# One function for u and for the gated z on ScalarE, between two table loads, and another order of feeds, scans and sums in the turns of the stack

## The diff under test

Before, ScalarE made the sigmoids of u and of z from an exponential, a logarithm and a second exponential, three functions of one table, and VectorE multiplied them in. Now ScalarE applies Silu to both and writes u and the gated z itself, between a load of the table that holds Silu and a load of the one with exponential and logarithm. The bias with its sign turned, which the expert layer before the stack prepared on GpSimd, is gone, as are the buffers of the sigmoids. VectorE, in another order: scan (u,1) ahead of feed (u,1,0), and the feeds (u,2,0) and (u,3,0) between the scans 3 and 4. TensorE, in another order: the sum of step 6 stands in the next turn ahead of center, add_out ahead of begin_y, project_x one sum earlier, and the spread of B one sum later.

```diff
@@ -808,8 +808,7 @@
         y_summed = marks("y_summed", steps)
 
         squared, var_logged, rooted = (marks(k, NORMS) for k in ("squared", "var_logged", "rooted"))
-        u_exped, u_logged, u_sig, z_exped, z_logged, z_sig, low_copied = (
-            marks(k, REST) for k in ("u_exped", "u_logged", "u_sig", "z_exped", "z_logged", "z_sig", "low_copied"))
+        low_copied = marks("low_copied", REST)
         magged, mag_exped, mag_logged, delta_copied = (marks(k, REST) for k in ("magged", "mag_exped", "mag_logged", "delta_copied"))
         du_copied = marks("du_copied", TURNS)
         decayed, rated = marks("decayed", steps), sem("m3_rated")
@@ -951,12 +950,13 @@
             spread_b(0)
             for u in TURNS:
                 more = u + 1 in TURNS
+                if u:
+                    add_up(u - 1, 6)
                 center(u + 1)
                 if u:
                     add_up(u - 1, 7)
+                    add_out(u + 1)
                 begin_y(u)
-                if u:
-                    add_out(u + 1)
                 variance(u + 1)
                 add_up(u, 0)
                 if more:
@@ -966,16 +966,16 @@
                     center(LAST[0])
                     variance(LAST[0])
                 add_up(u, 1)
+                if more:
+                    project_x(u + 1)
                 add_up(u, 2)
                 if more:
-                    project_x(u + 1)
                     project_dt(u + 1)
-                add_up(u, 3)
-                add_up(u, 4)
+                for j in (3, 4, 5):
+                    add_up(u, j)
                 if more:
                     spread_b(u + 1)
-                add_up(u, 5)
-                add_up(u, 6)
+            add_up(TURNS[-1], 6)
             center(AFTER[1])
             add_up(TURNS[-1], 7)
             add_out(AFTER[1])
@@ -1006,27 +1006,17 @@
                 activation(z[:, seq(b)], head[:, 0], ACT.Identity, scale=ln[:, 0, l:l + 1], bias=ln[:, 1, l:l + 1])\
                     .then_inc(shifted.sem, shifted.step(n))
 
-            def sigmoid_u(u):
+            def gates(u):
+                act.preload_act_table_set("silu_and_others")
                 act.wait_ge(convolved.sem, convolved.at(u))
                 for h in range(H):
-                    ins = activation(sig[:, h, :], head[:, h], ACT.Exp, scale=-1.0, bias=bias[:, u // 2, h:h + 1])
-                ins.then_inc(u_exped.sem, u_exped.step(u))
-                act.wait_ge(u_exped.sem, u_exped.at(u))
-                activation(sig[:], sig[:], ACT.Ln, bias=C.one[:]).then_inc(u_logged.sem, u_logged.step(u))
-                act.wait_ge(u_logged.sem, u_logged.at(u))
-                activation(sig[:], sig[:], ACT.Exp, scale=-1.0).then_inc(u_sig.sem, u_sig.step(u))
-
-            def exp_z(u):
+                    ins = activation(u_t[u % 2][:, h, :], head[:, h], ACT.Silu, bias=col[u // 2][:, 0, h:h + 1])
+                ins.then_inc(u_made.sem, u_made.step(u))
                 act.wait_ge(z_made.sem, z_made.at(u))
-                activation(sig_z[:], y_ps[u % 2], ACT.Exp, scale=-1.0).then_inc(z_exped.sem, z_exped.step(u))
-
-            def log_z(u):
-                act.wait_ge(z_exped.sem, z_exped.at(u))
-                activation(sig_z[:], sig_z[:], ACT.Ln, bias=C.one[:]).then_inc(z_logged.sem, z_logged.step(u))
-
-            def sigmoid_z(u):
-                act.wait_ge(z_logged.sem, z_logged.at(u))
-                activation(sig_z[:], sig_z[:], ACT.Exp, scale=-1.0).then_inc(z_sig.sem, z_sig.step(u))
+                if u >= 2:
+                    act.wait_ge(gated.sem, gated.at(u - 2))
+                activation(sz[u % 2][:], y_ps[u % 2], ACT.Silu).then_inc(sz_made.sem, sz_made.step(u))
+                act.preload_act_table_set("natural_log_exp_and_others")
 
             def copy_low(u):
                 act.wait_ge(x_made.sem, x_made.at(u))
@@ -1085,24 +1075,21 @@
                 decays(u, 3)
                 decays(u, 4)
                 if more:
-                    sigmoid_u(u + 1)
+                    gates(u + 1)
                 else:
                     square(LAST[0])
                     root(LAST[0])
                 decays(u, 5)
                 if more:
-                    exp_z(u + 1)
+                    copy_low(u + 1)
                 decays(u, 6)
                 if more:
-                    copy_low(u + 1)
-                    log_z(u + 1)
                     softplus(u + 1)
                 decays(u, 7)
                 if more:
                     copy_delta(u + 1)
                     copy_du(u + 1)
                     decays(u + 1, 0)
-                    sigmoid_z(u + 1)
                     skips(u + 1)
             for n in (AFTER[1], LAST[1]):
                 square(n)
@@ -1166,22 +1153,13 @@
                     v.scalar_tensor_tensor(x[:, seq(b)], head[:, 0], ln[:, 1, l:l + 1], x[:, seq(b)], ALU.add, ALU.add)\
                         .then_inc(normed.sem, normed.step(n))
 
-            def make_u(u):
-                dve.wait_ge(u_sig.sem, u_sig.at(u))
-                for h in range(H):
-                    ins = v.scalar_tensor_tensor(u_t[u % 2][:, h, :], head[:, h], col[u // 2][:, 0, h:h + 1], sig[:, h, :], ALU.add, ALU.mult)
-                ins.then_inc(u_made.sem, u_made.step(u))
-
-            def make_sz(u):
-                dve.wait_ge(z_sig.sem, z_sig.at(u))
-                v.tensor_tensor(sz[u % 2][:], y_ps[u % 2], sig_z[:], ALU.mult).then_inc(sz_made.sem, sz_made.step(u))
-
             def make_du(u):
                 dve.wait_ge(mag_logged.sem, mag_logged.at(u))
                 v.scalar_tensor_tensor(head, head, 0.0, mag[:], ALU.max, ALU.add).then_inc(delta_made.sem, delta_made.step(u))
                 dve.wait_ge(delta_made.sem, delta_made.at(u))
                 if u:
                     dve.wait_ge(fed.sem, fed.at((u - 1, 3, 0)))
+                dve.wait_ge(u_made.sem, u_made.at(u))
                 v.tensor_tensor(du_ps, head, u_t[u % 2][:], ALU.mult).then_inc(du_made.sem, du_made.step(u))
 
             for h in range(H):
@@ -1196,18 +1174,16 @@
                 scan(u, 0)
                 if u:
                     close(u - 1)
+                scan(u, 1)
                 feed(u, 1, 0)
-                scan(u, 1)
                 scale(u + 1)
                 scan(u, 2)
+                scan(u, 3)
                 feed(u, 2, 0)
-                scan(u, 3)
+                feed(u, 3, 0)
                 scan(u, 4)
-                if more:
-                    make_u(u + 1)
-                else:
+                if not more:
                     scale(LAST[0])
-                feed(u, 3, 0)
                 scan(u, 5)
                 scan(u, 6)
                 if more:
@@ -1215,7 +1191,6 @@
                 scan(u, 7)
                 if more:
                     feed(u + 1, 0, 0)
-                    make_sz(u + 1)
                     feed(u + 1, 0, 1)
             close(TURNS[-1])
             scale(AFTER[1])
```

More of the change, by code:

```diff
@@ L777, in mamba_stack @@
     in_w, col, xp_w, dt_w, a_log, out_c = (name_w(k) for k in ("in_w", "col", "xp_w", "dt_w", "a_log", "out_w"))
-    x_low, bias, tap_w = C.stack["x_low"], C.stack["bias"], [w[:].rearrange("p k (h c) -> p k h c", h=H) for w in name_w("tap_rows")]
+    x_low, tap_w = C.stack["x_low"], [w[:].rearrange("p k (h c) -> p k h c", h=H) for w in name_w("tap_rows")]
     with ExitStack() as ctx:
@@ L787, in mamba_stack @@
         sq, rstd = (sb(f"m3_{k}", [P, 2, S]) for k in ("sq", "rstd"))
-        sig, sig_z, mag, skip = (sb(f"m3_{k}", [P, H, S]) for k in ("sig", "sig_z", "mag", "skip"))
+        mag, skip = (sb(f"m3_{k}", [P, H, S]) for k in ("mag", "skip"))
         banks = ps("m3_bank", [P, 8, 512])
@@ L1501, in moe @@
         next_mag, mean_w = sb("moe_next_mag", [P, 2, G]), sb("moe_mean_w", [P, 4, 2])
-        u_t, sz, x_low, delta, du, minus_bias = (C.stack[k] for k in ("u0", "sz0", "x_low", "delta0", "du0", "bias"))
+        u_t, sz, x_low, delta, du = (C.stack[k] for k in ("u0", "sz0", "x_low", "delta0", "du0"))
         dt_w, out_w = C.w["m30_dt_w"], [C.w[f"m3{l}_out_w"] for l in range(4)]
@@ L1838, in _ @@
                     ins.then_inc(next_tapped, 1)
-                nc.gpsimd.tensor_scalar(minus_bias[:, l], C.w[f"m3{l}_col"][:, 0, :], -1.0, None, ALU.mult)
             pool.wait_ge(next_mean, 1)
@@ L3046, in __init__ @@
         self.stored = ctx.enter_context(semaphore(nc, "stored"))
-        kept = [ctx.enter_context(nc.sbuf_tensor(f"m3_{n}", [P, *shape], F32)) for n, shape in (("du0", [2, SEQ]), ("bias", [4, 2]))]
+        kept = ctx.enter_context(nc.sbuf_tensor("m3_du0", [P, 2, SEQ], F32))
         self.mask = ctx.enter_context(nc.sbuf_tensor("mask16", list(w["c_mask"].shape), BF16))
@@ L3062, in __init__ @@
         self.stack = {"u0": lent[:, 0:2, :], "sz0": lent[:, 2:4, :], "x_low": lent[0:64, 4:6, :], "delta0": lent[:, 6:8, :],
-                      "du0": kept[0], "bias": kept[1]}
+                      "du0": kept}
```

## What the kernel has to compute

```python
xz = x @ in_w
u, z = jnp.split(xz, 2, axis=-1)
uc = cb + sum((up[:, k:k + L, :] * cw[:, k] for k in range(D_CONV)))
u = jax.nn.silu(uc)
proj = u @ xpw
delta = jax.nn.softplus(dt @ dtw + dtb)
def step(h, inp):
    d_t, b_t, c_t, u_t = inp
    dA = jnp.exp(d_t[..., None] * A)
    h = dA * h + (d_t * u_t)[..., None] * b_t[:, None, :]
    y = jnp.einsum('bdn,bn->bd', h, c_t)
    return (h, y)
...
y = jnp.moveaxis(ys, 0, 1) + u * Dp
y = y * jax.nn.silu(z)
return y @ ow
...
x = _layer_norm(y + x, ln_w[i], ln_b[i])
```

## Where the time went without the edit

| what | value |
|---|---|
| median of 3 runs | 715.13 us (701.91 to 723.77) |
| profiled execution, its own time | 699.07 us |
| profiled execution, span of its slowest core | 697.2 us |
| busy, share of the span | PE 78%, DVE 74%, ACT 55%, POOL 53% |
| the stack's scans, first to last start | 324.0 to 537.4 us |
| scan (u,7) starts, two turns in a row | 401.88 and 429.29 us |
| mean granted clock of TensorE | 0.919 |

### One profiled run, no edit

One profiled execution on the slowest core, in us unless ns is written; L12 is line 12 of the kernel. 1 busy time (PEld: TensorE's weight loads), 2 busy tenths in 40 slices (PEclk: granted clock), 3 DMA queues, 4 the chain that ended last, 5 costly groups with the idle time before them and its releaser, 6 DMA issues. The chain is left out here.

```text
span 697.2 us, 8796 instructions; the slowest of 8 cores (690.7 to 697.2 us)
## 1 busy us (share of the span) xinstructions
PE 543.8 (78%) x2695; PEld 375.9 (54%) x2695; DVE 515.3 (74%) x827; ACT 385.0 (55%) x986; POOL 367.4 (53%) x226
## 2 busy tenths in 40 slices
PE   6009107899886689994999999899996898989896
PEld 4009004557563257772776676677765435754474
DVE  4899876467467957546999999999999175537553
ACT  4550002567428424345878878779775167346833
POOL 0558000146212812313989989889899286207620
PEclk9559557999998899996999999999999999989999
DMA  2888100000003300006254264362460000000000
GB/s 64 269 293 269 46 0 1 1 1 2 1 16 86 127 0 1 0 3 184 65 206 139 92 227 102 130 227 64 165 224 4 1 1 1 1 0 1 2 1 15
DMA packets 24683, 52.88 MB, mean 76 GB/s; under 512 B 8863, under 2 KB 11964, under 8 KB 24124
## 3 DMA queue, kind: packets, MB, share of 16 engines
q1 hardware_dynamic: 23628, 52.16, 23.6%
q10 hardware_dynamic: 1008, 0.17, 0.1%
HBM read 51.69 MB, written 0.56 MB: 75 GB/s over the span
## 5 line engine op out<-in xcount | busy, mean ns | idle before, releaser
L1243 POOL TENSOR_TENSOR m_hs<-m_hs,m_c_ring 128x1024 f32<-128x1024 f32 x64 | 149.8, 2363 | 14.4 <-DVE m_hs L1129 14.4
L1129 DVE TENSOR_TENSOR_SCAN m_hs<-m_bank,m_inp 128x1024 f32<-128x1024 f32 x64 | 144.4, 2278 | 2.3 <-ACT m_bank L1066 1.7
L948 PE MATMUL m_bank<-m_hs,w_c_ident 128*128 128x256 f32 x512 | 123.8, 391 | 1.9 <-POOL m_hs L1243 1.9
L948 PEld LDWEIGHTS m_bank<-m_hs,w_c_ident 128*128 128x128 f32 x512 | 96.7, 194 | 24.5 <-POOL m_hs L1243 7.7
L1235 POOL TENSOR_TENSOR m_inp<-m_b_ring,m_du 128x1024 f32<-128x1024 f32 x24 | 56.7, 2361 | 23.2 <-DMA m_b_ring<-m_rows 23.2
L1066 ACT ACTIVATE m_bank<-w_c_pos,m_decay 128x255 f32<-128x255 f32 x128 | 53.1, 462 | 13.1 <-DVE m_hs L1129 12.9
L1066 ACT ACTIVATE m_bank<-m_delta,m_decay 128x255 f32<-128x255 f32 x128 | 53.1, 463 | 12.8 <-DVE m_hs L1129 12.6
L2666 PE MATMUL p_gbank<-p_prod,w_c_ident 128*128 128x128 f32 x112 | 14.6, 293 | 38.9 <-POOL p_prod L2635 38.9
L1145 DVE TENSOR_TENSOR m_inp<-m_b_ring,m_bank 128x1024 f32<-128x1024 f32 x32 | 38.6, 1205 | 4.2 <-DMA m_b_ring<-m_rows 4.2
L2878 ACT ACTIVATE p_ht<-p_tps 32x512 f32<-32x512 f32 x1 | 1.1, 1072 | 66.2 <-PE p_tps L2886 66.2
L2007 POOL TENSOR_TENSOR a_prob<-a_prob,a_rden 128x512 f32<-128x512 f32 (+1 forms) x16 | 23.5, 1468 | 25.3 <-DVE a_rden L2300 25.3
(11 more groups left out here) (506 smaller groups left out, 1379.2 us busy)
## 6 DMA issues: line engine op xcount, KB each, us to landing
m_c_ring<-m_rows SPq DMA_DIRECT2D x36, 512.0 KB, 9.7
m_b_ring<-m_rows SPq DMA_DIRECT2D x27, 512.0 KB, 9.4
w_m_tap_rows<-in_m_tap_rows SPq DMA_DIRECT2D x4, 512.0 KB
m_b_ring<-m_rows SPq DMA_DIRECT2D x8, 256.0 KB, 5.9
w_m_in_w<-in_m_in_w SPq DMA_DIRECT2D x5, 256.0 KB
w_c_pos<-in_c_pos SPq DMA_DIRECT2D x1, 1024.0 KB, 8.1
w_moe_gate<-in_moe_gate SPq DMA_DIRECT2D x1, 1024.0 KB
w_moe_up<-in_moe_up SPq DMA_DIRECT2D x1, 1024.0 KB
```

The source lines that it names most:

```text
L948: ins = mm(y_ps[u % 2][:, h], C.ident[:], hs[:, q % 2, h, s, :], start=False, stop=j == STEPS[-1] and s == 3)
L1129: v.tensor_tensor_scan(flat(hs[:, q % 2, h]), flat(dA[h]), flat(inp[:, q % 2, h]), 0.0, ALU.mult, ALU.add)\
L1243: nc.gpsimd.tensor_tensor(hs[:, q % 2, h], hs[:, q % 2, h], c_ring[:, q], ALU.mult)\
```

## Timing with the edit

New time over old: 0.9935, so faster.

The kernel became a little faster. Over 22 runs each its median is 697.09 us against 701.7 us before. The ratio is 0.9935, 95% interval 0.9913 to 0.9957, which is 4.6 us less (3.0 to 6.1). In some runs, before and after alike, the cores of a die run at a lower clock and the time is some per cent longer; every ratio here is taken without them, and two of the three runs behind the 715.13 us of the first table were such.

A forecast was written before the change was run, and what follows sets the result against it. VectorE was taken to set the pace in the stack's turns. Of 1.4 us a turn removed, waits left 0.5, 3.5 us in all; off the middle of 699.07 and 715.13 us this gave 704 us, range 691 to 718.

The forecast's parts named there:

- the starting point, 707 us: The time before that the forecast started from: the middle of the profiled 699.07 us and the median of 715.13 us.
- Within 2%: The outcome class of a time within 2% of before, given 88%; faster and slower by over 2% had 6% each.
- the gain of 3.5 us: Seven turns of the stack at 0.5 us each, left after two new waits are set against 1.4 us a turn.
- ten us on 707: Slower case: waits of 1.8 and 0.5 us plus 0.5 us at the first feed, 2.8 against 1.4 a turn; 718 us.
- VectorE sets the pace, so 1.4 us a turn lie on the path.: Turns of the stack: VectorE, busy 26.62 of 27 us, loses two makings of u and one of gated z; 9.8 us in all.
- two separate waits of VectorE: New waits in each turn: about 0.5 us ahead of scan (u,5) and another 0.4 us at scale.
- VectorE waits about 0.5 us behind load, u, z and load: Ahead of scan (u,5): load, u, z, load take some 4.1 us where 2.3 stood, delaying its decays; wait about 0.5 us.
- Scale waits 0.4 us more, since begin_y stands in between.: At scale: TensorE does begin_y (1.02 us) between add_out and variance, where only 0.5 us was free; 0.4 us more.
- GpSimd could follow by at most 1.8 us.: In each turn GpSimd's busy share makes 25.6 us of 27.4, limiting its gain to 1.8 us; earlier scan (u,1) helps.
- The later spread of B: Part of the slower case: TensorE's later spread holds up the first feed by 0.5 us a turn.

## Looking back

### Why the prediction was right in direction, and where its steps were off

The main cause of the measured outcome: the passes taken off VectorE gained nothing by themselves, because a loop over ScalarE's table loads and TensorE's fixed order then set the turn; it was the new orders of VectorE and TensorE, added to the new gates, that made the kernel faster. With Silu and its loads alone, and the two orders as before, the turn took 27.64 us against 27.41 before, and the kernel 1.0020 times the time before (1.0003 to 1.0038). With the new orders as well the turn took 27.05 us and the kernel 0.9935 (0.9913 to 0.9957). That is 0.6 us a turn from the orders, and 1.1 us once, at the end.

- The time. 704 us were forecast and 697.09 us measured, inside 691 to 718; most of the difference is the starting point, 707 us, where 22 runs of before have a median of 701.7. "Within 2%" was right. That the gain of 3.5 us met 4.6 us (3.0 to 6.1) is in part luck: all 3.5 us were to come from the turns, which gave 2.6 us, and 1.2 us came from the end of the stack, which was not foreseen. Two figures are slightly off: TensorE's row has 24.98 us and not 24.97, and ten us on 707 make 717 and not 718.
- "VectorE sets the pace, so 1.4 us a turn lie on the path." The work did leave: VectorE's busy time fell from 26.62 to 25.78 us of every 27, which is 26.62 x 27.41 / 27 - 25.78 x 27.05 / 27 = 1.2 us a turn. But VectorE no longer sets the pace after that, and only 0.36 us a turn came back. This is the step that failed: what held the rest back was taken to be two separate waits of VectorE, and it was a loop through GpSimd and TensorE.
- "VectorE waits about 0.5 us behind load, u, z and load" (the two table loads with Silu for u and for z between them). The place and size were right: 0.62 us, and the four took 3.9 us where 4.1 were estimated. But its price was wrong. With the loads left out the wait vanished and the turn stayed at 27.05 us; the first feed waited 0.88 us instead of 0.23.
- "Scale waits 0.4 us more, since begin_y stands in between." It waited 0.16 us.
- "GpSimd could follow by at most 1.8 us." It was busy for 25.54 us of 27, and its idle time cannot all be used: it must wait for scan 0 and scan 1 in each turn, and these wait for a feed that waits for the spread of B (TensorE's copy of rows of B to all partitions), which stands behind the sum of GpSimd's own step 5. Seven operations in a row (16.3 us), sum and spread (3.2 us) and feeds, scans and gate (7.6 us) make the 27.1 us. With VectorE's order put back, which sets a feed of 1.13 us ahead of scan 1 again, the turn went from 27.05 to 28.18 us, longer by just that feed.
- The later spread of B was named as the risk, a cost of 0.5 us. It was both more and less. It is a link of the loop that sets the turn now; put back ahead of the sum of step 5, though, the turn became 27.75 us, since TensorE then stood idle for 1.55 us at the spread until delta was copied, while the sums 5, 6 and 7 that the gate needs lay behind it.
- Not foreseen: the end of the stack. In the last turn nothing of a next turn follows, so GpSimd's lag counts in full. Scan 1 ahead of the feed gives GpSimd its work 1.1 us earlier, and the idle time ahead of the last gate fell from 6.3 to 5.1 us. With VectorE's order put back it was 6.2 us.
- That idle time of an engine that is not the slowest of its stage costs nothing, as the section on the time before says, does not hold here. TensorE was less busy than VectorE and GpSimd, and yet its idle 1.3 us at the spread, with all of its order put back, went with a turn of 27.63 us where the changed kernel took 27.05.

On the price of a load: the Trainium skill, "ScalarE: Activation LUTs", section "What ACT_TABLE_LOAD costs", counts a drain of about 1.38 us beside the load of 1.28 us. In this case's trace the load takes 1.283 us and no drain shows: the decays end at 416.81 us, the load runs from 416.82, and u starts at 418.12. The measurement decides: a switch cost 1.28 us here.

What stays open: how much of the 0.36 us a turn the new orders would give with the old gates, since they were never run without Silu. VectorE's work before was 27.0 us of each 27.41, so they could have given most of it. ScalarE's own order changed as well (a small copy stands ahead of the decays of step 6 and no longer behind them), and its share was not tested. It is also open whether a turn could be brought below 27 us. One loop takes 27.05 us with the spread behind the sum of step 5, the other 27.02 us with it ahead and no loads; another order was not tried.

### What to carry to other kernels

When several engines are each busy for over nine tenths of a stage, ask of a pass that you take off the busiest one which loop over the engines closes next, and add that loop up; the longest loop limits the gain, and not the work removed. In an engine with a fixed order, an operation that waits for a late input holds all that stand behind it: place it where its input is just there, behind sums that are ready. A change of order can be worth nothing or less without its partner on another engine, so test the parts one by one: here each of the two orders alone, with the new gates, was no faster than the kernel before (turns of 28.18 and 27.63 us against 27.41, both times 1.0028), and both together were (27.05 us, 0.9935).

### What the runs showed of the hardware

TensorE's clock fell for a moment in some turns in the middle of the stack, and only in the two kernels in which it stood idle for 1.3 to 1.6 us ahead of the spread of B. With the spread put back, 16 of 56 turns were 1.69 us longer than the others, with all of TensorE's order put back 7 of 56. The timeline of core 1, two turns of the kernel with the spread put back, the sums of steps 5 and 6:

```profile
373.08 5.41 PE L947 MATMUL m_bank<-m_hs,w_c_ident 128*128 128x256 f32 x16
```

```profile
402.52 3.72 PE L947 MATMUL m_bank<-m_hs,w_c_ident 128*128 128x256 f32 x16
```

Sixteen passes took 5.41 us in one and 3.72 us in the other, 1.69 us more. The windows of the slow one (busy times of PE, PEld, DVE, ACT and POOL, then the granted clock) show why:

```profile
371.50:374.00 2.50, 1.98 (x8) 1.46 (x9) 2.50 (x2) 2.50 (x7) 1.65 (x2) 0.95 1.04 282
374.00:376.00 2.00, 2.00 (x6) 1.54 (x5) 1.97 (x3) 2.00 (x7) 2.00 (x2) 0.50 1.00 326
376.00:378.00 2.00, 2.00 (x8) 1.68 (x7) 2.00 (x1) 0.39 (x1) 2.00 (x2) 0.71 1.02 381
```

The granted clock was 0.50 from 374 to 376 us, which is 1.2 GHz of 2.4, after TensorE had been idle for 1.55 us ahead of the spread at 372.02, and it was back at 1.00 from 378 us. Between 356 and 514 us no core of the other six kernels fell below 0.9 for 2 us. In the first turn of the stack the same fall came earlier and in another kernel too. With Silu alone it came on all 8 cores, for 3.4 us between 345 and 354 us, after 1.23 us of idle time ahead of the spread; with TensorE's order put back and 1.22 us of idle time it came on 3 cores. Core 1 with Silu alone:

```profile
350.00:352.00 2.00, 2.00 (x7) 1.62 (x6) 1.97 (x3) 2.00 (x6) 2.00 (x1) 0.54 1.04 336
352.00:354.00 2.00, 2.00 (x8) 1.59 (x7) 2.00 (x1) 0.49 (x2) 2.00 (x2) 0.61 1.01 389
```

There the first scan to the first gate took 32.3 to 33.2 us, against 30.4 to 31.9 us before. So the 1.4 us by which Silu alone was slower than before can be this fall; that it gained nothing is read from its turns. That the idle stretch brings the fall is not shown: other turns of the same kernel ran through with the same idle time, and TensorE idled for 1.32 us ahead of add_out in two of the kernels without falls. The slow turns do explain why the kernel with the spread put back came out at 1.0063 of the time before, 4.4 us: two of them in each core are 3.4 us, six longer turns (27.75 against 27.41) 2.0 us, and the shorter end of the stack gives back 1.1 us, together 4.3 us.
